# Splitting the last pair's output by item: item 1 in other PSUM banks, four residual pieces, an early store and two small ones

### What does this kernel compute?

```python
x = x + _L0_cond_ref(x, cond_8, W_base, b_base, As, Bs)
...
def step(acc, params):                       # over the 8 experts, dense_w is 0 but for the best two
    g, u, d, we = params
    return (acc + we[:, None, None] * _gemma_mlp(x, g, u, d), None)
out, _ = jax.lax.scan(step, jnp.zeros_like(x), (skill_gate, skill_up, skill_down, dense_w.T))
out = out + _gemma_mlp(x, shared_gate, shared_up, shared_down)
# _gemma_mlp: gelu(x @ gate) * (x @ up) @ down, with 1024 inner columns
x = x + out
```

### What was edited?

In the last pair alone the down products of item 1 are summed in `l0_ps[m]`, columns 0 to 255, in place of `out_ps[m]`, columns 256 to 511. The residual is made in four pieces of 128x256, item 0's two first. These wait for the last step that has products of item 0 (step 21, a shared one, counted from 0), not for step 23. Item 0's 256 KB are stored by one DMA as soon as both its pieces are there, then each half of item 1 by one of 128 KB. The waits at the end are for these three stores.

```diff
--- before.py
+++ after.py
@@ -68,6 +68,8 @@
     for j in range(CHUNKS):
         KINDS += [(True, j)] + [(False, j * PER_S + i) for i in range(PER_S)]
 
+    LAST_OF_FIRST_ITEM = max(s for s, (is_shared, n) in enumerate(KINDS) if is_shared or n < 2 * QUARTERS)
+
     ctx = ExitStack()
     with ctx:
         def sb(name, shape, dt=F32):
@@ -149,9 +151,16 @@
         out_ready = sem("out_ready")
         y_done = sem("y_done")
         y_stored = [sem(f"y_stored{m}") for m in range(KH)]
+        last_y_done, last_y_stored = sem("last_y_done"), sem("last_y_stored")
 
         x_v = x.rearrange("(b k p) t -> p (b k) t", p=P, k=KH)
         outT_v = outT.rearrange("(k p) t -> p k t", p=P)
+
+        def out_of(it, i, m):
+
+            if isinstance(it, int) and it == PAIRS - 1 and i == ITEMS - 1:
+                return l0_ps[m][:, 0:T]
+            return out_ps[m][:, i * T:(i + 1) * T]
 
         def parity(it):
             return it % 2 if isinstance(it, int) else it & 1
@@ -230,9 +239,15 @@
             with sp.Fori(1, PAIRS - 1) as it:
                 load_pair(it)
             load_pair(PAIRS - 1, last=True)
-            store_y(PAIRS - 1)
+            last = (PAIRS - 1) * PT
+            sp.wait_ge(last_y_done, KH)
+            sp.dma_start(outT_v[:, :, last:last + T], y[:, :, 0:T]).then_inc(last_y_stored, 16)
             for m in range(KH):
-                sp.wait_ge(y_stored[m], 16 * PAIRS)
+                sp.wait_ge(last_y_done, KH + m + 1)
+                sp.dma_start(outT_v[:, m, last + T:last + PT], y[:, m, T:PT]).then_inc(last_y_stored, 16)
+            for m in range(KH):
+                sp.wait_ge(y_stored[m], 16 * (PAIRS - 1))
+            sp.wait_ge(last_y_stored, 16 * (1 + KH))
 
 
         @block.gpsimd
@@ -434,6 +449,20 @@
             def quarter_part(it, r):
                 dve.wait_ge(w_hi_done, it * ROUTED + (r + 1))
                 lo_part(w_lo[:, r % SPLIT, :], w_raw[:, r % RAW, :], w_hi[:, r % SPLIT, :]).then_inc(w_lo_done, 1)
+
+            def last_residual(i, m):
+
+                it = PAIRS - 1
+                if i < ITEMS - 1:
+                    dve.wait_ge(down_done, it * STEPS + LAST_OF_FIRST_ITEM + 1)
+                elif m < KH - 1:
+                    dve.wait_ge(out_ready, it * (KH - 1) + (m + 1))
+                else:
+                    dve.wait_ge(down_done, it * STEPS + STEPS)
+                if i == 0:
+                    dve.wait_ge(y_stored[m], 16 * it)
+                nc.vector.tensor_tensor(y[:, m, i * T:(i + 1) * T], out_of(it, i, m), x1_chunk(x1, it, i, m), ALU.add) \
+                  .then_inc(last_y_done, 1)
 
             def residual(it, m):
 
@@ -515,8 +544,9 @@
             with dve.Fori(1, PAIRS - 1) as it:
                 pair(it)
             pair(PAIRS - 1, last=True)
-            for m in range(KH):
-                residual(PAIRS - 1, m)
+            for i in range(ITEMS):
+                for m in range(KH):
+                    last_residual(i, m)
 
 
         @block.tensor
@@ -614,19 +644,20 @@
                 pe.wait_ge(hid_lo_done, it * STEPS + (s + 1))
                 if is_shared:
                     hi, lo = s_hi[:, n, :], s_lo[:, n, :]
-                    products = [(0, i * T, i * T) for i in range(ITEMS)]
+                    products = [(0, i * T, i) for i in range(ITEMS)]
                 else:
                     i = n // (2 * QUARTERS)
                     hi, lo = w_hi[:, n % SPLIT, :], w_lo[:, n % SPLIT, :]
-                    products = [(c * CW, c * T, i * T) for c in range(QC)]
+                    products = [(c * CW, c * T, i) for c in range(QC)]
                 for m in range(KH):
                     if s == 0 and earlier(it):
                         pe.wait_ge(y_done, it * KH + (m + 1 - KH))
-                    for n, (chunk, from_col, to_col) in enumerate(products):
+                    for n, (chunk, from_col, i) in enumerate(products):
                         w = slice(chunk + DOWN + m * P, chunk + DOWN + (m + 1) * P)
                         h = slice(from_col, from_col + T)
-                        ins = product(out_ps[m][:, to_col:to_col + T], (hi[:, w], lo[:, w]),
-                                      (hid_hi[:, s % HB, h], hid_lo[:, s % HB, h]), s == 0 and n == 0, False,
+                        ins = product(out_of(it, i, m), (hi[:, w], lo[:, w]),
+                                      (hid_hi[:, s % HB, h], hid_lo[:, s % HB, h]),
+                                      s == 0 and (n == 0 or it == PAIRS - 1), False,
                                       items_share_bank=True)
                     if m == KH - 1:
                         ins.then_inc(down_done, 1)
```

### What did one profiled run look like?

How to read it: one execution, slowest core, us unless ns; L and a number is a source line. 1 busy time by engine, 2 the same in 40 slices (tenths; PEclk the granted TensorE clock), 3 DMA queues, 4 the chain that set the end, 5 groups by cost and what they waited for, 6 DMA issues and landing times.

```text
span 426.2 us, 9098 instructions
## 1 busy us (share of the span) xinstructions
PE 419.2 (98%) x3646; PEld 416.9 (98%) x3646; DVE 282.6 (66%) x369; ACT 229.9 (54%) x302; POOL 4.9 (1%) x9
## 2 busy tenths in 40 slices
PE   8899999999999999999999999999999999999996
PEld 7899999999999999999999999999999999999996
DVE  6899684886667576476567847568565666665643
ACT  5686473575556445465445745356545545555441
POOL 2100000000000000000000000000000000000000
PEclk9999999999999999999999999999999999999999
DMA  4875552374544443234544324423434543342001
GB/s 158 313 246 179 185 186 63 123 268 154 187 132 148 143 149 103 70 126 150 198 149 142 132 84 139 149 75 110 146 116 149 197 150 113 115 142 77 2 2 49
DMA packets 14086, 58.79 MB, mean 138 GB/s; under 512 B 1376, under 2 KB 3680, under 8 KB 14048
## 3 DMA queue, kind: packets, MB, share of 16 engines
q1 hardware_dynamic: 14048, 58.24, 39.7%
HBM read 56.14 MB, written 2.10 MB: 137 GB/s over the span
## 4 chain that ended last, share of the span: by engine, by line
PE 97%; DVE 1%; DMA 1%; issue 0%
PE gate_ps L527 10%; PE out_ps L527 10%; PE up_ps L527 10%; PE gate_ps L528 10%; PE up_ps L528 10%; PE out_ps L528 10%; PE out_ps L529 10%; PE gate_ps L529 10%; PE up_ps L529 10%; PE l_ps L527 1%; PE l_ps L528 1%; PE l_ps L529 1%; PE out_ps L654 1%; DMA small_in<-small 1%; DVE x L421 0%; DVE y L446 0%
## 5 line engine op out<-in xcount | busy, mean ns | idle before, releaser
L388 DVE TENSOR_TENSOR w_lo<-w_raw,w_hi 128x1536 fp32r<-128x1536 f32 x64 | 112.2, 1754 | 4.8 <-ACT w_hi L290 4.7
L297 ACT ACTIVATE gelu<-gate_ps 128x512 f32<-128x512 f32 x96 | 57.2, 596 | 95.9 <-PE gate_ps L529 95.9
L290 ACT ACTIVATE w_hi<-w_raw 128x1536 fp32r<-128x1536 f32 x64 | 94.8, 1481 | 0.0
L309 ACT ACTIVATE hid_hi<-hid 128x512 fp32r<-128x512 f32 x96 | 60.7, 632 | 61.7 <-DVE hid L457 42.2
L460 DVE SCALAR_TENSOR_TENSOR hid<-gelu,route_w,up_ps 128x512 f32<-128x512 f32 x64 | 47.7, 746 | 68.7 <-PE up_ps L529 43.6
L388 DVE TENSOR_TENSOR hid_lo<-hid,hid_hi 128x512 fp32r<-128x512 f32 x96 | 66.0, 688 | 19.0 <-ACT hid_hi L309 19.0
L527 PE MATMUL gate_ps<-x_hi,w_lo 128*128 128x256 f32 x256 | 71.0, 277 | 0.0
L528 PE MATMUL gate_ps<-x_lo,w_hi 128*128 128x256 f32 x256 | 70.9, 277 | 0.0
L529 PE MATMUL gate_ps<-x_hi,w_hi 128*128 128x256 f32 x256 | 70.9, 277 | 0.0
L527 PE MATMUL up_ps<-x_hi,w_lo 128*128 128x256 f32 x256 | 70.9, 277 | 0.0
L528 PE MATMUL up_ps<-x_lo,w_hi 128*128 128x256 f32 x256 | 70.9, 277 | 0.0
(11 more groups left out here) (78 smaller groups left out, 819.8 us busy)
## 6 DMA issues: line engine op xcount, KB each, us to landing
w_raw<-experts SPq DMA_DIRECT2D x64, 768.0 KB, 4.4
s_raw<-shared SPq DMA_DIRECT2D x8, 384.0 KB, 3.7
x_in<-x SPq DMA_DIRECT2D x4, 512.0 KB, 5.1
outT<-y SPq DMA_DIRECT2D x8, 256.0 KB, 2.7
small_in<-small SPq DMA_DIRECT2D x1, 293.0 KB, 3.0
base<-base_wT SPq DMA_DIRECT2D x1, 256.0 KB, 4.3
```

The lines of the kernel that those rows point to most:

```text
L290: nc.scalar.activation(w_hi[:, r % SPLIT, :], w_raw[:, r % RAW, :], ACT.Copy).then_inc(w_hi_done, 1)
L297: nc.scalar.activation(gelu[:, s % 2, :], gate_ps[s % 2][:], ACT.Gelu_apprx_tanh) \
L309: nc.scalar.activation(hid_hi[:, s % HB, :], hid[:, s % 2, :], ACT.Copy).then_inc(hid_hi_done, 1)
L388: return nc.vector.tensor_tensor(out, value, hi.bitcast(F32), ALU.subtract)
```

### What were the times without the change?

| | |
|---|---|
| time, median of 3 runs | 428.86 us (428.12 to 429.2) |
| the profiled execution's own time | 428.0 us |
| its span in the trace | 426.2 us |
| PE busy | 419.2 us (98%) |
| DVE busy | 282.6 us (66%) |
| ACT busy | 229.9 us (54%) |
| outT<-y stores | 8 of 256 KB, median 2.7 us to landing |

### What was predicted before the run?

The prediction took TensorE to bound the kernel up to the last product. Behind it, -0.27 (residual) - 0.37 (last store) + 0.07 (rows, extra issue) made about -0.6 us, giving 428.3 us, range 427.5 to 429.1.

### Did it help?

Change in run time: -0.19%.

The changed kernel takes 427.67 us (median of 22 runs, 427.07 to 428.83), the kernel before in the same comparison 428.63 us (22 runs, 427.86 to 429.27). The ratio is 0.9981 with a 95% interval of 0.9974 to 0.9988, which is 0.8 us (0.5 to 1.1) less: faster, by less than 0.3%. The forecast of 0.6 us less lies in that interval. The forecast time of 428.3 us was counted from 428.86 us, the median of three runs; 427.67 us lies 0.17 us above the lower end of its range.

The account below looks back on a forecast made before the run.

Parts of the forecast that it names:

- The products end at the same moment: TensorE's products: none added or removed, so their end stays and only what comes behind can move.
- The last residual takes about 0.42 us instead of 0.69: Last residual after the products: 256 columns instead of 512, saving 0.27 us.
- Item 0's pieces fit between the last split and item 1's first sum, and its store leaves near 421.3: VectorE, 420.36 to 421.57 us: both residuals of item 0 fit; their 256 KB store is through before the last one.
- The reading of the last store before the change: End of the kernel before: second store issued about 423.0, landing 2.5 us later, then 0.7 us to the span's end.
- The term that failed in size: Last store of 128 KB instead of 256 KB: about 0.38 us of data instead of 0.75, saving 0.37 us.
- The 0.07 us given back: Stores at the end: pieces of 1 KB a row and one more issue and wait cost 0.05 to 0.1 us.
- Three issues in a row make the last store land later: Rival at the last stores, with half-length rows too: end slips 0.4 us to 429.3 us; chance of slower 0.04.

Follow-up runs that it names:

- the repeat: The changed kernel itself, unaltered, timed again against the kernel before: ratio 0.9979 (0.9967 to 0.9991), tail 2.95 us.
- the two kernels with rows of 1 KB: Last pair's `y` laid out item by item, in the kernel before (1.0014) and in the four pieces with new banks stored by halves (1.0003).

### Why was the prediction right in its time and short by a term in its sum?

The main cause of the 0.8 us is that the last pair's output leaves in other stores. The last one is now 128 KB, with no other store's data moving when its own begin, and lands 1.98 us after its issue begins; before, it was 256 KB right behind another 256 KB, and took 2.74. A smaller part is the last residual of half the width. With the four residual pieces and the new banks kept but the stores made by halves as before, the kernel took 0.9996 of the time before (0.9987 to 1.0005). With the changed stores but item 0's held back until item 1's first piece was done it took 0.9990 (0.9980 to 1.0000), and the whole change 0.9981 (0.9974 to 0.9988). In the traces, the time from the end of the last matmul to the end of the span (the tail) went from 3.98 to 2.97 us, in these steps:

- The last residual of 128x256 instead of 128x512: 0.23 us (3.98 to 3.75, with the stores as before).
- Item 0's store ahead, item 1 in one store of 256 KB: 0.58 us (3.75 to 3.17). About 0.2 of it is the place in the queue: of two stores by halves the first landed after 2.53 us and the second after 2.74. The rest goes with the form of the store: 256 KB of one item in both output halves landed after 2.2 us. This split rests on a comparison of stores within the traces, not on a run of its own.
- Item 1 in two stores of 128 KB instead of one of 256: 0.20 us (3.17 to 2.97).

The three sum to 1.01 us. The timed difference is 0.8 us (0.5 to 1.1), and 0.9 us in the repeat, and agrees with it. Holding item 0's store back in the changed kernel cost 0.51 us (2.97 to 3.48), half of it because SyncE, busy with the other issues, started the last one 0.27 us later.

Step by step:

- "The products end at the same moment": right. 3646 matmuls and 419.2 against 419.4 us of PE, and the last one ended at 422.22 before and 422.33 after. Over all eight profiles of this case it ended between 422.17 and 423.11, whatever the edit, so 0.1 us is scatter.
- "The last residual takes about 0.42 us instead of 0.69": right, 424 ns, and the last issue came 0.27 us sooner behind the last matmul (0.76 to 0.49). The Trainium skill, page "VectorE: DVE Perf Modes", section "The TRN2 errata — SBUF-src ops pay a fixed extra latency per instruction", has (N + 151) / 0.96 ns for an fp32 tensor_tensor. That makes 424 ns for 256 columns and 691 for 512, and the traces have 424 and 692.
- "Item 0's pieces fit between the last split and item 1's first sum, and its store leaves near 421.3": right. They started at 420.39 us, took 0.75 us together, and the store was issued at 421.17.
- The reading of the last store before the change was off. The 2.5 us that it gave to the landing are those of the store ahead; the last one took 2.74, so it landed at 425.7 and not 425.5, with 0.47 us to the end of the span instead of 0.7. The data of both took 1.7 us (423.13 to 424.84), not 1.5.
- The term that failed in size is the last store's. The sum gave it 0.37 us less for half the bytes and 0.07 back for short rows and one more issue, 0.3 in all. It landed 0.76 us sooner after its issue (2.74 to 1.98): 0.52 of that is data that end sooner, and 0.24 is a shorter time from the last data to the landing (0.87 to 0.63), which the sum took for constant. Told by what changed, half the size within one output half is worth 0.54 (2.52 to 1.98, both with nothing ahead) and the free queue 0.22 (2.74 to 2.52), for which the sum had no term. The 2.52 is the first of the two stores by halves in the kernel before. So the tail fell by 1.0 us instead of 0.6, and the forecast came within the interval of the timed difference partly because that interval is 0.6 us wide.
- The 0.07 us given back were not seen in the changed kernel as a whole, but the rows are right: with rows of 1 KB read and nothing else changed, the kernel before had a tail 0.1 us longer, and took 1.0014 of the time (1.0002 to 1.0026).
- "Three issues in a row make the last store land later", the way to the other side: not in the changed kernel, where item 0's issue is over before the last matmul ends. Where item 0's store was held back the three did follow each other, and the last issue started 0.27 us later.

The Trainium skill, page "DMA: Bandwidth & Descriptors", section "Anatomy of one DMA — SWDGE (gpsimd) path", has a DMA as a fixed part of about 2.0 us plus bytes over 436 GB/s, most of the fixed one being the write's confirmation. By that, an estimate for 128 KB less is 0.3 us. The two last stores with nothing ahead of them, 256 KB of one item and 128 KB, differ by 0.2 (2.18 and 1.98), and their fixed part comes out at 1.6 to 1.7 us, from another issuer than that section's. Nor is most of it confirmation here: 0.8 to 0.9 us pass from the start of the issue to the first data, and 0.4 to 0.6 from the last data to the landing. The measurement decides.

How long a store takes to land behind its last data hardly changes with what else is in the queue in these traces. 256 KB of one item took 0.37 us with nothing behind them and 0.44 with 256 KB right behind; 128 KB took 0.63 us with the queue empty and 0.62 at the end of a burst of 512 KB; 256 KB of both items in one output half took 0.74 to 0.92. The Trainium skill, page "DMA: Bandwidth & Descriptors", section "Latency and other measured facts", lets a lighter load on the memory make the fixed part smaller; these figures do not show it. Row length in `y` is ruled out as the cause, by the two kernels with rows of 1 KB (0.84 and 0.91 us for their last stores). Size alone doesn't order the figures either. Which rows of the output a store writes is what differs between the forms, but no run varied it alone, so the cause of this time stays open.

The new banks have no gain of their own: with them and the pieces alone, only the residual's 0.23 us came. They are what lets item 0 be read while item 1 is still being summed. The Trainium skill, page "PSUM — Partial Sum Buffer", section "PSUM bank collisions raise a hardware error", forbids two engines on one bank and quadrant at once, whether or not their bytes overlap. No run here shows that.

### What carries over to other kernels?

When a kernel ends in stores, look at what is in the DMA queue when the last one is issued, not only at its own size: group the outputs by when their last sum is done, so that finished ones leave under the last products, and keep a small piece for the end. Look at the form of the store too, and at the queue of issues on the engine that makes them. Here the store ahead, together with storing item 1 by itself, was worth 0.58 us of tail, of which about 0.2 is the free queue; halving the last store was worth 0.2, and halving the last residual 0.23. The whole tail was 4 us of 429, which bounds what such a change can bring. Here one profile's tail told variants apart better than a dozen timings: two profiles of one kernel were 0.02 us apart, where the ratios' intervals are 0.8 us wide.

### What did the runs show that was not expected?

- The time from a store's last data to its landing is no constant: 0.37 to 0.92 us for the 19 stores of the last pair in eight profiles, and it goes with the form of the store. From the last landing to the end of the span it is 0.47 to 0.48 us in all of them.
- The issue of a store on SyncE took 0.35 us for 256 KB in rows of 2 KB, and 0.40 us for the same 256 KB in rows of 1 KB. For 128 KB it took 0.33 to 0.35 us, but 0.45 to 0.47 where it came right behind another issue.
- The second of two stores by halves, issued 0.68 us after the first, has its first data 0.87 us after its issue, where the first had them after 0.85. The first's data are through about when the second's begin; the second's then take 0.99 us where the first's took 0.83.
- The moment of the last matmul scatters by 0.9 us between profiles (422.17 to 423.11). Between the kernel before and the one with rows of 1 KB the VectorE operation that makes `hid` starts 0.1 us apart at 32 us and 0.9 us apart at 182 us, and the last residual is still 0.9 us apart. What delays it between those points was not looked for.

The operation at 32 and at 182 us in the kernel before, then in the one with rows of 1 KB:

```profile
32.20 0.74 DVE L460 SCALAR_TENSOR_TENSOR hid<-gelu,route_w,up_ps 128x512 f32<-128x512 f32 x1
...
182.05 0.74 DVE L460 SCALAR_TENSOR_TENSOR hid<-gelu,route_w,up_ps 128x512 f32<-128x512 f32 x1
```

```profile
32.30 0.75 DVE L470 SCALAR_TENSOR_TENSOR hid<-gelu,route_w,up_ps 128x512 f32<-128x512 f32 x1
...
182.95 0.74 DVE L470 SCALAR_TENSOR_TENSOR hid<-gelu,route_w,up_ps 128x512 f32<-128x512 f32 x1
```
